# Feed-forward: five width chunks of 128 with a folded tail, and a down-projection in three single-pass products

**Trace summary.** One profiled execution on the slowest core, in us unless ns is written; L12 is line 12 of the kernel. 1 busy time (PEld: TensorE's weight loads), 2 busy tenths in 40 slices (PEclk: granted clock), 3 DMA queues, 4 the chain that ended last, 5 costly groups with the idle time before them and its releaser, 6 DMA issues. The chain is left out here.

```text
span 5421.2 us, 94387 instructions
## 1 busy us (share of the span) xinstructions
PE 4895.7 (90%) x28624; PEld 3062.0 (56%) x28624; DVE 3618.5 (67%) x8579; ACT 2746.1 (51%) x5162; POOL 1341.3 (25%) x1296
## 2 busy tenths in 40 slices
PE   6999889998977799999989999998699989899997
PEld 5887767886754233333333333332488867688776
DVE  6887337886447777777766777772688844688733
ACT  5666116664125155555555555556366631466611
POOL 4444115443139000000000000000544411444410
PEclk9999999999999599999999999999899999999999
DMA  2000100001014200000011000000100110000102
GB/s 70 17 17 30 36 15 18 17 17 48 17 51 114 33 13 14 13 13 13 14 24 14 13 13 13 13 13 20 60 18 17 34 31 13 20 17 17 36 28 70
DMA packets 197187, 145.02 MB, mean 27 GB/s; under 512 B 73464, under 2 KB 190976, under 8 KB 193792
## 3 DMA queue, kind: packets, MB, share of 16 engines
q1 hardware_dynamic: 138416, 120.60, 9.2%
q10 hardware_dynamic: 58496, 20.98, 1.5%
HBM read 82.40 MB, written 25.56 MB: 20 GB/s over the span
## 5 line engine op out<-in xcount | busy, mean ns | idle before, releaser
L1188 DVE TENSOR_REDUCE d_chunk_max<-d_s 128x1 f32<-128x512 f32 (+3 forms) x2304 | 1325.4, 639 | 231.0 <-PE d_s L1054 119.3
L1151 ACT ACTIVATE d_probs<-d_st 128x1024 f32<-128x1024 f32 (+1 forms) x1152 | 1076.4, 978 | 708.1 <-PE d_st L1084 450.4
L1051 PE MATMUL d_s<-d_k,d_q 96*128 96x512 bf16 (+3 forms) x2304 | 763.9, 381 | 64.2 <-DMA d_k<-parts_dram 62.1
L307 ACT ACTIVATE probs_s<-scores_s,nbias_s,rnorm_s 128x256 f32<-128x256 f32 x1024 | 601.4, 589 | 333.9 <-DVE nbias_s L349 333.9
L1084 PE MATMUL d_st<-d_q,d_k 99*128 99x512 bf16 (+1 forms) x2304 | 681.8, 376 | 65.4 <-issue 39.5
L1106 PE MATMUL d_o<-d_probs,d_v 128*32 128x512 f32 (+3 forms) x4608 | 620.9, 576 | 0.2 <-ACT d_probs L1151 0.2
L1051 PEld LDWEIGHTS d_s<-d_k,d_q 96*128 96x128 bf16 x2304 | 197.3, 98 | 737.3 <-DVE d_chunk_max L1188 507.4
L343 DVE CUSTOM_DVE_ANT_0 scores_s<-ring_s,masks 128x256 f32<-128x256 f32 x1024 | 382.8, 419 | 252.6 <-PE ring_s L240 242.1
L533 ACT ACTIVATE gate_s<-ag_ps_s,b 114x512 f32<-114x512 f32 x192 | 132.0, 688 | 706.7 <-PE ag_ps_s L501 706.7
L240 PE MATMUL ring_s<-kT_s,qT_s 128*128 128x256 f32 x2048 | 471.9, 384 | 10.8 <-DVE hT_low_s L334 10.8
L1228 POOL COPY d_v<-V 128x544 f32 (+1 forms) x15 | 10.0, 666 | 1778.4 <-PE d_o L1106 1778.4
(11 more groups left out here) (142 smaller groups left out, 8029.0 us busy)
## 6 DMA issues: line engine op xcount, KB each, us to landing
rope_raw_s<-in_rope_dram SPq DMA_DIRECT2D x128, 128.0 KB, 3.5
parts_dram<-c_partsT ACTq DMA_DIRECT2D x32, 384.0 KB, 3.2
d_q<-parts_dram SPq DMA_DIRECT2D x96, 128.0 KB, 4.5
d_k<-parts_dram SPq DMA_DIRECT2D x96, 128.0 KB, 7.5
h_s<-X SPq DMA_DIRECT2D x128, 64.0 KB
mlp_h_s<-X SPq DMA_DIRECT2D x32, 256.0 KB
h_s<-X SPq DMA_DIRECT2D x128, 63.5 KB
mlp_h_s<-X SPq DMA_DIRECT2D x32, 254.0 KB
```

The lines of the kernel that those rows point to most:

```text
L307: nc.scalar.activation(probs[:, cur.slot, head], scores[:, head], ACT.Exp, bias=nbias[:, cur.slot, head:head + 1], scale=rnorm[:, cur.slot ...
L1051: mm = nc.tensor.matmul(s_ps[:, slot, 0:w], q[0:SROWS, b, t * P:(t + 1) * P], k[0:SROWS, b, c * GW:c * GW + w], start=True, stop=not last)
L1151: nc.scalar.activation(probs[:, n % 4, :, col:GW], st[:, n % 2, :, col:GW], ACT.Exp).then_inc(exp_made, 1)
L1188: nc.vector.tensor_reduce(chunk_max[:, t, c:c + 1], s_ps[:, slot, 0:w], AX.X, ALU.max).then_inc(s_read, 1)
```

**Starting point.**

| What | Value |
|---|---|
| Time, median of 3 runs | 5425.63 us (5425.5 to 5431.75) |
| Span of the profiled execution | 5421.2 us |
| PE busy over the span | 4895.7 us (90%) |
| DVE, ACT, POOL busy | 3618.5, 2746.1, 1341.3 us |
| Up-projection matmuls (L501), three groups | 314.8 + 308.2 + 307.4 us, 2,304 matmuls |
| Down-projection matmuls (L512) | 340.5 us, 1,536 records |
| ScalarE cast of a 128x512 tile (L522) | 0.62 us |
| Granted TensorE clock, most slices | 0.9 or more of full speed |

**Reference program.**

```python
HID = int(256 * 4 * 2 / 3)          # 682
h = shift_token(x)
mu = h.mean(-1, keepdims=True)
var = h.var(-1, keepdims=True)
h = (h - mu) / jnp.sqrt(var + 1e-05) * lg + lb
h = h @ w1 + b1                      # 256 -> 2 * 682
a, g = jnp.split(h, 2, axis=-1)
h = a * jax.nn.gelu(g, approximate=False)
x = x + h @ w2 + b2                  # 682 -> 256
```

**Modification.** The hidden width becomes five full chunks of 128 and a tail of 42. The host lays out the tail's columns of w1 so that one product yields both halves: the value half in rows 0 to 41 and the gate half from row 64 on. u and w2 are each split into a high and a low float32r part: u by a ScalarE cast and a GpSimd subtraction per chunk, w2 once a layer, behind w1. The down-projection sums high x high, high x low and low x high. For the first two tiles it takes chunks 0 to 4 first and the tail after. The layer norm writes in place, so the next load waits for the transposes.

```diff
-CW = -(-HID // NC)
+FULL = (NC - 1) * P
+TAIL = HID - FULL
+GATE_ROW = 64
+W1_COLS = 2 * FULL + GATE_ROW + TAIL
...
# window_attention, scalar, ahead of the last tile
+                    for chunks in W2_PIECES:
+                        nc.scalar.copy(m.w2_parts[0][:, chunks], m.w2[:, chunks]).then_inc(sem.w2_high_made, 1)
...
# mlp, sync
-                sp.wait_ge(sem.ln_applied, GT * (before + g))
+                sp.wait_ge(sem.mhT_made, GT * (before + g))
...
# mlp, tensor
-                    for half in range(2):
-                        cols = slice(half * HID + c * CW, half * HID + c * CW + w)
+                    starts = [c * P, FULL + c * P] if c < NC - 1 else [2 * FULL]
+                    rows = P if c < NC - 1 else GATE_ROW + TAIL
+                    for half, col in enumerate(starts):
...
-                for t in range(GT):
-                    if t == 0:
-                        pe.wait_ge(sem.u_made, NC * count + NC)
-                    if t >= 2:
-                        pe.wait_ge(sem.mx_added, GT * count + t - 1)
-                    for c, w in enumerate(widths):
-                        mm = nc.tensor.matmul(y_ps[:, t % 2, 0:D], u[0:w, c, t * P:(t + 1) * P], m.w2[0:w, c],
-                                              start=(c == 0), stop=(c == NC - 1))
+                def y_part(t, c):
+                    for n, parts in enumerate(SPLIT_PRODUCTS):
+                        mm = nc.tensor.matmul(y_ps[:, t % 2, 0:D], u_parts[parts[0]][:, c, t * P:(t + 1) * P], w2[parts[1]][:, c],
+                                              start=(c == 0 and n == 0), stop=(c == NC - 1 and n == len(SPLIT_PRODUCTS) - 1))
+                    return mm
+
+                pe.wait_ge(sem.u_split, NC * count + NC - 1)
+                for t in range(2):
+                    for c in range(NC - 1):
+                        y_part(t, c)
+                pe.wait_ge(sem.u_split, NC * count + NC)
+                for t in range(2):
+                    y_part(t, NC - 1).then_inc(sem.y_made, 1)
+                for t in range(2, GT):
+                    pe.wait_ge(sem.mx_added, GT * count + t - 1)
+                    for c in range(NC):
+                        mm = y_part(t, c)
                     mm.then_inc(sem.y_made, 1)
...
# mlp, scalar
+            def u_high(c, w, count, earlier):
+                act.wait_ge(sem.u_made, NC * count + c + 1)
+                if c == 0 and earlier:
+                    act.wait_ge(sem.y_made, GT * count)
+                nc.scalar.copy(u_parts[0][0:w, c], u[0:w, c]).then_inc(sem.u_high_made, 1)
...
+                    first, half = (0, 1) if c < NC - 1 else (GATE_ROW, 0)
+                    nc.scalar.activation(gate[0:w, c % 2], ag_ps[first:first + w, c % 2, half], ACT.Gelu,
+                                         bias=m.b1[first:first + w, 1, c:c + 1], scale=1.0).then_inc(sem.gelu_made, 1)
+                    if c >= 1:
+                        u_high(c - 1, widths[c - 1], count, earlier)
+                u_high(NC - 1, widths[NC - 1], count, earlier)
...
# mlp, gpsimd
+            def u_low(c, w, count, earlier):
+                pool.wait_ge(sem.u_high_made, NC * count + c + 1)
+                if c == 0 and earlier:
+                    pool.wait_ge(sem.y_made, GT * count)
+                nc.gpsimd.tensor_tensor(u_parts[1][0:w, c], u[0:w, c], u_parts[0][0:w, c].bitcast(F32), ALU.subtract).then_inc(sem.u_split, 1)
...
-                if more:
-                    token_rstds(nc, m, sem, pool, count + 1)
+                for c, w in enumerate(widths):
+                    u_low(c, w, count, earlier)
+                    if c == 2 and more:
+                        token_rstds(nc, m, sem, pool, count + 1)
```

More of the change, by code:

```diff
@@ L26 @@
 NC = -(-HID // P)
-CW = -(-HID // NC)
+FULL = (NC - 1) * P
+TAIL = HID - FULL
+GATE_ROW = 64
+W1_COLS = 2 * FULL + GATE_ROW + TAIL
+assert 0 < TAIL <= GATE_ROW
 NH = 16
@@ L101, in layernorm_tokens @@
     for t in range(GT):
-        nc.vector.tensor_scalar(m.mlp_hn[:, t], m.mlp_h[:, t], m.mlp_mv[:, t, 0:1], m.mlp_rstd[:, t:t + 1],
+        nc.vector.tensor_scalar(m.mlp_h[:, t], m.mlp_h[:, t], m.mlp_mv[:, t, 0:1], m.mlp_rstd[:, t:t + 1],
                                 ALU.subtract, ALU.mult).then_inc(sem.ln_applied, 1)
@@ L153, in window_attention @@
         groups = layers * NG
-        W1_PIECES = [(k, slice(half * HID, (half + 1) * HID)) for k in range(KC) for half in range(2)]
+        W1_PIECES = [(k, slice(half * W1_COLS // 2, (half + 1) * W1_COLS // 2)) for k in range(KC) for half in range(2)]
+        W2_PIECES = [slice(half * NC // 2, (half + 1) * NC // 2) for half in range(2)]
         W_PIECES = [(c, cols) for cols in (slice(0, 2 * INNER), slice(2 * INNER, 3 * INNER)) for c in range(KC)]
@@ L436, in _ @@
                 nc.gpsimd.tensor_tensor(m.w1_parts[1][:, k, cols], m.w1[:, k, cols], m.w1_parts[0][:, k, cols].bitcast(F32), ALU.subtract)
+            for n, chunks in enumerate(W2_PIECES):
+                pool.wait_ge(sem.w2_high_made, len(W2_PIECES) * layers + n + 1)
+                nc.gpsimd.tensor_tensor(m.w2_parts[1][:, chunks], m.w2[:, chunks], m.w2_parts[0][:, chunks].bitcast(F32), ALU.subtract)
 def mlp(nc, m, sem, before):
-    widths = [min(CW, HID - c * CW) for c in range(NC)]
+    widths = [P] * (NC - 1) + [TAIL]
     with ExitStack() as ctx:
@@ L448, in ps @@
             return ctx.enter_context(nc.psum_tensor(name + m.tag, shape, dt))
-        X, hn = m.X, m.mlp_hn
+        X, hn = m.X, m.mlp_h
         hT = sb("mhT", [P, KC, GW])
@@ L456, in mlp @@
         u = sb("u", [P, NC, GW])
+        u_parts = [sb("u" + n, [P, NC, GW], F32R) for n in ("_high", "_low")]
+        w2 = m.w2_parts
         xb = sb("xb", [P, GT, D])
@@ L496, in body @@
                         pe.wait_ge(sem.u_made, NC * count + c - 1)
-                    for half in range(2):
-                        cols = slice(half * HID + c * CW, half * HID + c * CW + w)
+                    starts = [c * P, FULL + c * P] if c < NC - 1 else [2 * FULL]
+                    rows = P if c < NC - 1 else GATE_ROW + TAIL
+                    for half, col in enumerate(starts):
                         for n, (k, parts) in enumerate((k, parts) for k in range(KC) for parts in SPLIT_PRODUCTS):
-                            mm = nc.tensor.matmul(ag_ps[0:w, c % 2, half], w1[parts[0]][:, k, cols], hT_parts[parts[1]][:, k],
+                            mm = nc.tensor.matmul(ag_ps[0:rows, c % 2, half], w1[parts[0]][:, k, col:col + rows], hT_parts[parts[1]][:, k],
                                                   start=(n == 0), stop=(n == KC * len(SPLIT_PRODUCTS) - 1))
@@ L524, in _ @@
             act.wait_ge(sem.w_mlp_in, m.w_mlp_count(before))
+            act.wait_ge(sem.u_cleared, 2 * (before // NG) + 2)
             for half in range(2):
                 high_parts(half, before)
+            def u_high(c, w, count, earlier):
[3 more added lines that the diff above has]
+                nc.scalar.copy(u_parts[0][0:w, c], u[0:w, c]).then_inc(sem.u_high_made, 1)
             def body(g, count, earlier, more):
@@ L532, in body @@
                         act.wait_ge(sem.u_made, NC * count + c - 1)
-                    nc.scalar.activation(gate[0:w, c % 2], ag_ps[0:w, c % 2, 1], ACT.Gelu, bias=m.b1[0:w, 1, c:c + 1],
-                                         scale=1.0).then_inc(sem.gelu_made, 1)
+                    first, half = (0, 1) if c < NC - 1 else (GATE_ROW, 0)
[4 more added lines that the diff above has]
+                u_high(NC - 1, widths[NC - 1], count, earlier)
                 if more:
@@ L541, in _, with hidden @@
         def _(dve):
-            def hidden(c, w, count):
+            def hidden(c, w, count, earlier):
                 dve.wait_ge(sem.gelu_made, NC * count + c + 1)
+                if earlier:
+                    dve.wait_ge(sem.u_split, NC * (count - 1) + c + 1)
                 nc.vector.scalar_tensor_tensor(out=u[0:w, c], in0=ag_ps[0:w, c % 2, 0], scalar=m.b1[0:w, 0, c:c + 1],
@@ L576, in body @@
                         layernorm_tokens(nc, m, sem, dve, count + 1)
-                    if c == 0 and earlier:
-                        dve.wait_ge(sem.y_made, GT * count)
-                    hidden(c, w, count)
+                    hidden(c, w, count, earlier)
                 if more:
@@ L590, in _ @@
         def _(pool):
+            for parts in u_parts:
+                nc.gpsimd.memset(parts[:, NC - 1].bitcast(F32), 0.0).then_inc(sem.u_cleared, 1)
+            pool.wait_ge(sem.u_cleared, 2 * (before // NG) + 2)
             pass_gate(pool, sem, sem.w_mlp_in, m.w_mlp_count(before))
+            def u_low(c, w, count, earlier):
[3 more added lines that the diff above has]
+                nc.gpsimd.tensor_tensor(u_parts[1][0:w, c], u[0:w, c], u_parts[0][0:w, c].bitcast(F32), ALU.subtract).then_inc(sem.u_split, 1)
             def body(g, count, earlier, more):
@@ L1375 @@
```

(25 more changed lines are left out.)

**Estimate beforehand.** The prediction took TensorE to bound the 32 feed-forward groups. Its terms, 28 x 0.5 - 4 x 2 + 6, gave about +12 us and a forecast of 5,438 us, range 5,395 to 5,490; chance of slower by over 0.2%: 0.48.

**Effect.** Change in run time: +1.3%.

The changed kernel takes 5498.5 us (median of 4 runs, 5492.3 to 5503.9) beside 5428.7 us (also the median of 4) of the kernel before on the same chip: ratio 1.0128, 95% interval 1.0113 to 1.0142, so it is slower by 1.1 to 1.4%. The profiled execution has a span of 5494.3 us, 73.1 more than before.

What follows compares the result with a forecast made beforehand.

Steps and rivals of the forecast that it cites:

- the price of a pass: Split down-projection: a single pass of 256 columns costs 0.122 us, with weight loads expected to keep up.
- The rival: Down-projection: loads not fully overlapped, each pass costs 0.190 us, 4.9 us more a group, about 5,590 us; no separate chance.
- the chain and its length: Split of u, rstd, layer norm, chunk 4's product: down-projection starts about 4.9 us after the last up-projection, not 1.75 to 2.
- 2.8 us lost: Feed-forward group: loss counted for the down-projection's later start behind the split of u.
- its wait for the first's addition: Down-projection: the third tile waits some 0.6 us for the first tile's addition.
- that the passes after the wait all cost 0.122 us, 8.8 us in all: Down-projection: 72 passes at 0.122 us replace 48 records in about 10.3 us, removing 1.5 us a group.
- 0.5 was forecast: Feed-forward groups other than the last ones: 0.5 us lost each, 28 x 0.5 in the sum.
- the gain of 2 us in the last groups: Last feed-forward group of each layer: lacks the layer norm, so gains some 2 us, 4 x 2 in the sum.
- 1.5 us for casting w2 at a layer's entry: Feed-forward layers: casting w2 adds about 1.5 us in each of four layers, 6 us in the sum.

**Why the prediction was wrong.**

The direction was forecast as the likeliest, but the forecast of 5,438 us, at most 5,490, fell 60 us short of the measured 5498.5, and its sum was +12 us where +70 were measured.

**The main cause.** The split of u into a high and a low part loses more than the cheaper products give. The down-projection starts about 5.0 us after the last up-projection instead of 1.75 to 2, with TensorE waiting 0.27, 0.83 and 2.22 us in between, because the layer norm of the next group stands behind an rstd that GpSimd makes only after its third split; and after the last of these waits TensorE runs at half clock, 18 passes in 3.66 us at a mean granted clock of 0.53. With the rstd moved one split ahead, and nothing else, the kernel took 5415.4 us. With the wait filled by unused matmuls, the start of the down-projection being as late as in the changed kernel, the clock stayed at 1.00, 30 passes came in 3.66 us, and the kernel took 5442.1. With the split down-projection taken out and the folding kept, the tail padded to 128 rows, it took 5378.7: the folding gains 52 us, the split down-projection costs 120.

**Right: the price of a pass.** 0.122 us was forecast: half of the 0.214 us between float32 records, and the 0.015 or so by which a split product's 0.23 exceeds 0.214. At full clock it is 0.12. The rival, that a load of 0.19 us would set the pace, is out: loads of 0.192 us stand beside passes every 0.12.

**Right: the chain and its length.** The layer norm moving back behind the third split and the rstd, the product of chunk 4 (the last full chunk) held up on VectorE, and a start about 4.9 us after the last up-projection: measured 5.0, the layer norm itself at 606.8 instead of 604.2. In the sum this stands as 2.8 us lost, although 4.9 less 1.75 to 2 is 2.9 to 3.15; measured 3.3. The third of a group's four tiles writes where the first one's result stood, and its wait for the first's addition was forecast at 0.6 us; the trace shows 0.57 us between the two passes instead of 0.12, and 0.22 before the next, 0.55 more in all.

**Wrong: that the passes after the wait all cost 0.122 us, 8.8 us in all.** This step failed. It took the wait as time lost and stopped there. The wait also costs the clock: 1.55 us a group in the first layer, where the inner groups (the second to the seventh of eight) follow each other at 31.09 us and, with the wait filled, at 29.54. Without it an inner group would have lost 29.54 - 28.86 = 0.68 us, and 0.5 was forecast. Before, TensorE's only pause there was 0.69 us, and the clock in that group was 1.00.

**Wrong: the gain of 2 us in the last groups.** They have no layer norm, but TensorE had no transposes to do either: in the first layer it waited 2.76 us, the granted clock over the next 3.66 us was 0.54, and the group gained only 0.2 us. With the wait filled it gained 1.6. So the clock is what the forecast lacked here too.

**Wrong: 1.5 us for casting w2 at a layer's entry.** It was 3.4, 3.7, 3.7 and 1.8 us in the four layers. In the second, two casts of 1.56 us lengthen TensorE's wait for ScalarE's copy from 0.94 to 2.44 us, as forecast, and the clock falls there too. These are a timeline and a stretch before, and then after:

```profile
1292.07 1.70 PE L227 MATMUL ring_s<-ident,probs_s 128*128 128x128 f32 x12 [0.94 <-ACT qT_s L293]
...
1292.07:1293.77 1.70, 1.70 (x13) 1.51 (x14) 0.00 (x0) 1.70 (x4) 1.62 (x3) 1.00 0.00 0
```

```profile
1305.84 1.56 ACT L295 CAST w_high_s<-w 128x768 fp32r<-128x768 f32 x2
1308.54 2.82 PE L232 MATMUL ring_s<-ident,probs_s 128*128 128x128 f32 x12 [2.44 <-ACT qT_s L300]
...
1308.54:1311.36 2.82, 2.82 (x13) 2.82 (x14) 0.00 (x0) 2.21 (x4) 2.82 (x2) 0.50 0.00 0
```

Twelve transposes take 2.82 us at a clock of 0.50 after the longer wait and took 1.70 at 1.00 after the shorter one. Not all of the 12.6 us belongs to the casts: with the split of u and w2 taken out and only the folding kept, the four entries still cost 4.7 us with a tail of 42 rows and 5.2 with 128, which the forecast did not have.

**Not in the sum at all: code that was not touched.** The causal attention took 17.5 us more. With twelve unused matmuls at the start of each feed-forward layer, which do little but move TensorE's later instructions, 15 of these went away and the kernel took 5484.2 us. The output projection's 5.4 us stay open.

By part, over all four layers of the two profiled executions, in us:

| Part | Forecast | Measured |
|---|---|---|
| 24 inner groups | +12 | +52.4 |
| four first groups | +2 | -13.8 |
| four last groups | -8 | +0.6 |
| entries of four layers | +6 | +12.6 |
| causal attention | 0 | +17.5 |
| output projection | 0 | +5.4 |
| the rest | 0 | -1.5 |
| sum | +12 | +73.2 |

With the wait filled the inner groups took 16.4 us more than before instead of 52.4, so 36 of the 40 us missed there are the clock. The first groups were forecast to lose 0.5 us each and gained 3 to 4. The folding alone, with 128 rows, already gained 10 of these 14 us; what the rest comes from is not shown. That this made the forecast look 16 us better is luck.

**What to carry to other kernels.**

A change that gives TensorE cheaper work and a longer chain ahead of it has to be priced twice where the chain ends: by the wait, and by the clock of what follows it. Here a wait of 2.2 us cost another 1.5 us. Before splitting work over a queue that already serves the next group, ask what in that queue is next on a critical path, and put that first: one line of order was worth 83 us. Price the cheaper work at its best as well: with that line moved, a group took 27.5 us, and it took 27.4 with plain float32 products and the tail padded, so the split itself gained nothing there. And when an operand has an odd height among full ones, fill it with zero rows and time it.

**What the runs showed of the hardware that was not expected.**

- The granted clock was 0.53 on average over 3.66 us, close to the lower of TensorE's two levels (1.2 of 2.4 GHz), behind waits of 2.22 us after two pauses of 0.27 and 0.83 us, and 0.50 behind 2.44 us at the second layer's entry. With the rstd moved one split ahead, behind waits of 1.89 us after matmuls without pause, it stayed at 1.00 in 21 of 24 inner groups and was 0.70 to 0.72 over 3.66 us in three. Behind 2.76 us in the last group of a layer it fell in all four layers of the changed kernel (0.50 to 0.70), and in three of four with the rstd moved. So the length of a wait alone does not tell in this range whether the clock falls.
- A change of the operand's height between 128 and 42 rows stops the weight loads for 0.33 us each time, 1.6 us in 48 records. The Trainium skill, TensorEngine Tiling (Array Packing), section Key Properties, says that changing the tiling mode, as against only the tile, drains the engine; the pauses of 0.33 us and the run in which 128 rows took them away agree with it, though the trace does not name the mode.
- The four layer-norm operations on VectorE took 2.33 us where GpSimd's split of 1.41 us ran beside them, 2.21 us beside a split of 1.29 with the rstd moved, and 1.38 before, with GpSimd idle. One of the four took the whole difference, 1.36 us instead of 0.41, and ended 0.15 us after the split did. The Trainium skill, SBUF — State Buffer, section SBUF: two separate sides, says that VectorE and GpSimd share one pair of ports, and that a GpSimd operation and a VectorE operation that uses the shared pair (in a two-port mode, or with two SBUF inputs) exclude each other for a whole instruction. That agrees with the 0.95 us; the runs do not show in which mode the layer norm ran.
- A stage with unchanged instructions took 1896 to 1899 us in five kernels, and 1908 and 1913 us in the two that share the same instructions on TensorE; moving those brought it from 1913 to 1899.
